# Cross-attention and feed-forward: tile remainders shared between VectorE and GpSimd, x normalised a slot later

## Chip, cores and metric

The kernel runs on one core of one Trainium2 chip. The metric is the device time in microseconds of one execution, the median over several. A core has a matrix engine (PE in the profile, its weight loads PEld), VectorE (DVE), ScalarE (ACT), GpSimd (POOL) and SyncE (SP). Here SP only issues DMAs.

## What is computed

Eight batches. `x` is 512 x 256 per batch, the context 1024 x 256, 16 heads of 64:

```python
x = x + xattn(layernorm(x), ctx, mask, Wq, Wkv, Wout, b_out)
x = x + ffn(layernorm(x), ln1_g, ln1_b, w1, b1, ln2_g, ln2_b, w2, b2)
# xattn: q = x Wq^T; k, v = split(ctx Wkv^T); per head softmax(mask(q k^T / 8)) v; then Wout, + b_out
# ffn:   layernorm, ternary(w1), + b1, gelu (erf), layernorm, ternary(w2), + b2
```

All of it is in float32.

## The kernel before

Three stages follow each other: a short first stage (the ternary weights and the first batch's normalised rows), the attention stage with about 1740 of the 2023 us, and the feed-forward stage. The change is in the attention stage alone.

**Steps and slots.** The attention stage is a loop of steps. A step is one quad (four heads) of one batch: 8 x 4 = 32 steps, with a step -1 ahead that prepares and two more behind that drain. `at = (batch, q)`, with q = 0 to 3. Each step has 16 slots. Each engine has its own program over the same slots, written out by hand, and they meet through semaphores alone. So an instruction waits behind all those that stand ahead of it on its own engine.

**PE's slot** (L751 to L773). First 16 transposes (L679) turn 128 x 512 of the probabilities of six slots ago into PSUM tile `t_ps`. Then six score matmuls (L695, L696) for the slot's 128 queries. Then, in 12 of the 16 slots, a unit (L641): a projection that makes a piece of q, k, v or of the output, for this step or a neighbour, as the table `UNITS` says. In the four slots 2, 6, 10 and 14 there is no unit; there the values (L711) multiply the transposed probabilities with v for one head. In slot 6, two transposes of a normalised tile of x (L770) stand between scores and values. Every slot's transposes wait until both halves of the last slot's `t_ps` have been copied out to `pt`: one half by ACT (L822), the other by DVE (L882).

**DVE's slot** (L884 to L943). The copy of its half of `t_ps` (L882); the mask bias and the row minimum of the scores (L913); the reciprocal of the row sums (L920). In the slots of the values, `burst` in the code, the copy stands behind these and behind the tile remainders (below), at L925. At the end of a slot stands what x needs: statistics in slot 0, their mean in slot 1, variance plus epsilon in slot 3, and in slot 4 the normalising itself (L942), which waits for GpSimd's power (L623).

**Tile remainders.** Float32 operands are multiplied as two parts, a rounded `hi` and a remainder `lo`. In the last step of a batch (q = 3) the next batch's operands are prepared from six tiles of 128 x 512: two of x (`xn`) and four of the context (`ctx`). ACT rounds two each in slots 2, 6 and 10 (L817), and DVE takes both remainders in the same slots (L924). Only two buffers (`raw_in`) hold them, so SP loads a tile once the one two places before it has its remainder (L435 to L450).

**GpSimd's slot** (L594 to L628). Weight splits in slots 1 (`wo`), 2 (`wq`), 5 (`wk`) and 10 (`wv`), each a rounding (L570) and a remainder (L573); in slot 12 (q = 3) and in slot 2 (q = 0) one half of the mask's bias (L600, L604); then the probabilities of the slot before times the reciprocal (L611); the remainder of a unit (L616); the value splits in slots 0 and 8; the power in slot 3; x plus the output bias (L628) in slot 4. PE's transposes of slots 2, 6, 10 and 14 wait for the L611 of GpSimd's slot two before.

**SP** issues the loads in a fixed order (L488 to L522). Two buffers `raw_w` take the weights in the order wq, wk, wv, wo; each load waits for the split of the weight that used its buffer before. `double_weights` copies a split weight to the other 64 partitions.

Of the kernel before, what the change touches and what calls it, by code (L numbers as in the profile page):

```python
# [55 lines left out]

X_STATS, X_MEAN, X_VAR, X_ADD, X_NORM = 0, 1, 3, 4, 4

# [7 lines left out]

WEIGHT_SPLITS = {1: ("wo", -1, 0), 2: ("wq", 1, 0), 5: ("wk", 1, 0), 10: ("wv", 1, 0)}
VALUE_SPLITS = {0: ("us", -1, 0), 8: ("us", -1, 1)}
TILE_SPLITS = {2: [("xn", 0), ("xn", 1)], 6: [("ctx", 0), ("ctx", 1)], 10: [("ctx", 2), ("ctx", 3)]}
PIECES = {"wo": 1, "wk": 1, "wq": 1, "wv": 1, "us": 2}  # L70
TILES_OF = {"xn": 2, "ctx": 4}
WEIGHTS = ("wq", "wk", "wv", "wo")
TILES_IN = [("xn", 0), ("xn", 1), ("ctx", 0), ("ctx", 1), ("ctx", 2), ("ctx", 3)]
RAW = 2
# [11 lines left out]
def valid(at, dn):  # L86

    return not isinstance(at[0], int) or 0 <= step(at) + dn < STEPS
# [15 lines left out]
def wait_step(eng, sem, at, per, off):  # L104

    wait(eng, sem, at[0], per * QUADS, per * at[1] + off)
# [7 lines left out]
def has_job(at, kind, dn):  # L114

    return valid(at, dn)
# [190 lines left out]
def attention_stage(nc, x, b_out, ctxT, mask, wq, wk, wv, wo, xnT, y):  # L307
# [4 lines left out]
    with ExitStack() as ctx:  # L312
# [42 lines left out]
        tile_hi = {k: sem(f"tile_hi_{k}") for k in TILES_OF}  # L355
        tile_split = {k: sem(f"tile_split_{k}") for k in TILES_OF}
        doubled = {w: sem(f"doubled_{w}") for w in ("wq", "wk", "wv")}
# [37 lines left out]
        def _(sp):  # L395
# [3 lines left out]
            def load_weights(at, kind, dn):  # L399
                if not valid(at, dn):  # L400
                    return
                if kind == "wq":
                    wait_step(sp, split["wv"], at, 2, 2 * dn)
                elif kind == "wk":
                    wait_step(sp, split["wo"], at, 2, 2 * dn - 2)
                elif kind == "wv":
                    wait_step(sp, split["wq"], at, 2, 2 * dn + 2)
                else:
                    if valid(at, 1):
                        wait_step(sp, split["wk"], at, 2, 4)  # L410
                    else:
                        wait_step(sp, split["wo"], at, 2, 0)
                w = {"wq": wq, "wk": wk, "wv": wv, "wo": wo}[kind]
                sp.dma_start(raw_w[:, WEIGHTS.index(kind) % 2], w[turn(at, dn)]).then_inc(loaded[kind], 16)

# [18 lines left out]
            def load_tile_in(at, kind, m):  # L434
                if not takes_tiles(at):  # L435
# [3 lines left out]
                before, m0 = TILES_IN[user]  # L439
                wait_batch(sp, tile_split[before], at, TILES_OF[before],  # L440
                           m0 + 1 + (TILES_OF[before] if p >= RAW else 0))
                dst = raw_in[:, p % RAW]
# [45 lines left out]
            def body(at):  # L488
# [22 lines left out]
                for kind, m in TILES_IN[RAW:2 * RAW]:  # L511
                    load_tile_in(at, kind, m)
                double_weights(at, "wq")
                load_weights(at, "wv", 1)
                double_weights(at, "wk")
                store_tile_of_y(at)
# [3 lines left out]
                double_queries(at, 1, 0)  # L520
                load_weights(at, "wo", 0)
                double_weights(at, "wv")  # L522
# [28 lines left out]
        def wait_tiles(eng, at, kind, dn, count):  # L551

            wait_batch(eng, tile_split[kind], at, TILES_OF[kind], count + TILES_OF[kind] * ((at[1] + dn) // QUADS))


        @block.gpsimd
        def _(pool):
# [34 lines left out]
            def body(at):  # L592
                b, q = at
                for s in range(SLOTS):  # L594
                    if s in WEIGHT_SPLITS and has_job(at, *WEIGHT_SPLITS[s][:2]):
                        split_weights(at, *WEIGHT_SPLITS[s])
                    if s == 12 and q == QUADS - 1 and valid(at, 1):
                        wait_batch(pool, mask_loaded, at, 16, 32)
                        wait_step(pool, masked, at, SLOTS, 0)
                        pool.tensor_scalar(mask_bias[:, 0], mask_raw[:], -MASKED, MASKED, ALU.mult,  # L600
                                           ALU.add).then_inc(bias_ready, 1)
                    if s == 2 and q == 0 and valid(at, 0):
                        wait_step(pool, masked, at, SLOTS, 0)
                        pool.tensor_scalar(mask_bias[:, 1], mask_raw[:], -MASKED, MASKED, ALU.mult,  # L604
                                           ALU.add).then_inc(bias_ready, 1)
# [7 lines left out]
                    if todo and todo[0] in "kq" and valid(at, todo[1]):  # L613
# [3 lines left out]
                                           halves(part(kind, m, k_hi, q_hi)).bitcast(F32), ALU.subtract)\  # L617
                            .then_inc(done[kind], 1)
                    if s in VALUE_SPLITS and has_job(at, *VALUE_SPLITS[s][:2]):
                        split_values(at, *VALUE_SPLITS[s])  # L620
# [243 lines left out]
        def _(dve):  # L864
# [19 lines left out]
            def body(at):  # L884
                for s in range(SLOTS):
# [31 lines left out]
                    if valid(at, de):  # L917
                        t = QT * ge + je
                        wait_step(dve, exped, at, SLOTS, SLOTS * de + t + 1)
                        dve.reciprocal(rinv[:, t:t + 1], rowsum[:, t:t + 1]).then_inc(inverted, 1)  # L920
                    for kind, m in TILE_SPLITS.get(s, []) if takes_tiles(at) else ():
                        src, hi, lo = tile_operands(kind, m)
                        wait_batch(dve, tile_hi[kind], at, TILES_OF[kind], TILES_OF[kind] + m + 1)
                        dve.tensor_tensor(lo, src, hi.bitcast(F32), ALU.subtract).then_inc(tile_split[kind], 1)  # L924
                    if burst and valid(at, dt):  # L925
# [396 lines left out]
```

## Time and profile before

| | |
|---|---|
| median of 3 runs | 2031.41 us (2030.7 to 2034.4) |
| the profiled execution | 2024.74 us |
| its span, first to last instruction | 2022.9 us |
| PE busy | 1895.6 us, 94% of the span |
| DVE busy | 1457.4 us, 72% |
| ACT busy | 1416.3 us, 70% |
| POOL busy | 1507.0 us, 74% |
| mean granted PE clock | 0.982 |

The profile shows one execution, so sums over its rows are set against 2024.74 us. A busy share is of the whole span; an idle time "<- DVE pt L882" is time in which the engine had nothing to do until that instruction of DVE signalled.

### The profile page before, as it was taken

The page shows a single profiled execution, that of the slowest core. Times are in us where ns is not written, and L with a number is a line of the kernel's source. Part 1 is how long each engine was busy: PE and PEld are TensorE (multiplying, and loading weights), DVE is VectorE, ACT ScalarE, POOL GpSimd, SP SyncE. Part 2 cuts the span into 40 slices and gives each one's busy share as a digit, 9 for nine tenths or more (in the row PEclk, how much of TensorE's full clock was granted, in tenths as well). Part 3 has the DMA queues.
Part 4 walks back from the last instruction along what each step waited for, and adds up shares of the span by engine and source line. Part 5 has one row for each costly group of instructions (what it writes and reads, how often), then busy time and mean ns, then how long its engine had stood idle before and what let it go on. Part 6 is the DMA issues. An engine that isn't in the chain of part 4 may idle for free. (4 is left out here: it accounts for less than half of the span.)

```text
span 2022.9 us, 58925 instructions
## 1 busy us (share of the span) xinstructions
PE 1895.6 (94%) x23772; PEld 1424.9 (70%) x23772; DVE 1457.4 (72%) x2966; ACT 1416.3 (70%) x2495; POOL 1507.0 (74%) x1383
## 2 busy tenths in 40 slices
PE   2899999999999999999999999999999999948998
PEld 1677677767777777777777777777777777626887
DVE  4577877777777767676777777777777677738996
ACT  2677777777777777777777777777777777716765
POOL 1677777787777777887777778877777778637885
PEclk7999999999999999999999999999999999978999
DMA  5433334343333433343324343333334333010100
GB/s 157 123 82 78 90 79 103 82 100 79 94 72 93 98 90 96 95 103 82 92 70 106 82 103 82 89 76 95 82 93 100 82 103 75 17 43 32 50 34 32
DMA packets 151589, 168.81 MB, mean 83 GB/s; under 512 B 77814, under 2 KB 100598, under 8 KB 151068
## 3 DMA queue, kind: packets, MB, share of 16 engines
q1 hardware_dynamic: 151276, 164.97, 32.6%
q8 instruction: 188, 3.08, 0.6%
q14 instruction: 77, 0.63, 0.1%
q0 software_dynamic: 48, 0.13, 0.1%
HBM read 63.33 MB, written 17.83 MB: 40 GB/s over the span
## 5 line engine op out<-in xcount | busy, mean ns | idle before, releaser
L611 POOL TENSOR_SCALAR probs<-probs,rinv 128x1024 f32<-128x1024 f32 x512 | 603.6, 1179 | 364.4 <-DVE rinv L920 363.6
L913 DVE CUSTOM_DVE_ANT_0 s_ps<-s_ps,mask_bias 128x1024 f32<-128x1024 f32 x512 | 629.9, 1230 | 139.8 <-PE s_ps L696 129.5
L851 ACT ACTIVATE probs<-s_ps,low 128x1024 f32<-128x1024 f32 x512 | 569.4, 1112 | 23.7 <-DVE low L913 23.7
L711 PE MATMUL m_ps<-pt,v_sb 128*64 128x512 f32 x2048 | 469.3, 600 | 0.9 <-DVE pt L882 0.9
L695 PE MATMUL s_ps<-k_hi,q_both 64*128 64x512 f32 x1024 | 442.0, 432 | 4.8 <-POOL k_lo L616 2.8
L696 PE MATMUL s_ps<-k_hi,q_both 64*128 64x512 f32 x1024 | 442.0, 432 | 0.0
L679 PEld LDWEIGHTS t_ps<-ident,probs 64*128 64x128 f32 x8192 | 314.6, 139 | 155.0 <-issue 143.3
L882 DVE COPY pt<-t_ps 128x512 f32<-128x512 f32 x512 | 349.5, 683 | 92.1 <-PE t_ps L679 84.4
L679 PE MATMUL t_ps<-ident,probs 64*128 64x64 f32 x8192 | 348.3, 224 | 43.7 <-DVE pt L882 39.1
L822 ACT ACTIVATE pt<-t_ps 128x512 f32<-128x512 f32 x512 | 306.1, 598 | 73.1 <-PE m_ps L711 34.1
L711 PEld LDWEIGHTS m_ps<-pt,v_sb 128*64 128x64 f32 x2048 | 135.9, 137 | 261.3 <-issue 260.9
L837 ACT ACTIVATE u_half<-m_ps 64x512 f32<-64x512 f32 x128 | 75.9, 593 | 221.4 <-PE m_ps L711 221.2
L898 DVE COPY u_raw<-m_ps 64x512 f32<-64x512 f32 x128 | 88.0, 688 | 194.9 <-PE m_ps L711 194.6
L641 PE MATMUL m_ps<-ctx_hi,wk_both 64*128 64x256 f32 x2048 | 207.2, 281 | 3.2 <-DVE ctx_lo L924 2.2
L695 PEld LDWEIGHTS s_ps<-k_hi,q_both 64*128 64x128 f32 x1024 | 193.3, 189 | 14.7 <-issue 4.5
L696 PEld LDWEIGHTS s_ps<-k_hi,q_both 64*128 64x128 f32 x1024 | 193.2, 189 | 8.2
L696 PE MATMUL s_ps<-k_lo,q_both 64*128 64x512 f32 x512 | 197.6, 386 | 0.0
L695 PE MATMUL s_ps<-k_lo,q_both 64*128 64x512 f32 x512 | 197.6, 386 | 0.0
L641 PE MATMUL m_ps<-wv_both,ctx_hi 64*128 64x256 f32 x2048 | 191.9, 281 | 0.1
L641 PEld LDWEIGHTS m_ps<-wv_both,ctx_hi 64*128 64x128 f32 x2048 | 172.5, 186 | 11.3 <-ACT unit_raw L801 3.1
L641 PEld LDWEIGHTS m_ps<-ctx_hi,wk_both 64*128 64x128 f32 x2048 | 173.4, 187 | 8.4 <-issue 2.4
L801 ACT ACTIVATE unit_raw<-m_ps 128x512 f32<-128x512 f32 x192 | 114.9, 598 | 89.0 <-PE m_ps L641 84.7
(139 smaller groups left out, 3935.3 us busy)
## 6 DMA issues: line engine op xcount, KB each, us to landing
q_both<-q_both SPq DMA_DIRECT2D x128, 256.0 KB, 3.8
wq_both<-wq_both SPq DMA_DIRECT2D x64, 256.0 KB, 4.8
wk_both<-wk_both SPq DMA_DIRECT2D x128, 128.0 KB, 3.2
wv_both<-wv_both SPq DMA_DIRECT2D x64, 256.0 KB, 5.1
raw_w<-in_wq SPq DMA_DIRECT2D x32, 256.0 KB, 5.5
raw_w<-in_wk SPq DMA_DIRECT2D x32, 256.0 KB, 2.6
raw_in<-in_ctxT SPq DMA_DIRECT2D x32, 256.0 KB, 4.6
raw_w<-in_wv SPq DMA_DIRECT2D x32, 256.0 KB, 5.6
```

Of the source, the lines that this page charges most:

```text
L611: pool.tensor_scalar(tile, tile, rinv[:, t:t + 1], 1.0, ALU.mult, ALU.mult).then_inc(normed, 1)
L641: last = pe.matmul(out(t), rows_in(w[rows]), rows_with(v[rows]), start=first, stop=final)
L679: last = pe.transpose(t_ps[:, h, col:col + DH], probs[rows, (QT * g + t) % (2 * QT), (2 * j + r) * P:(2 * j + r + 1) * P], ident[rows, rows])
L695: pe.matmul(s_ps[:, s % 2, low % 2], q[0:DH, g // 2, g % 2, qs], k[0:DH, low], start=first, stop=final)
L696: last = pe.matmul(s_ps[:, s % 2, high % 2], q[DH:P, g // 2, 1 - g % 2, qs], k[DH:P, high], start=first, stop=final)
L711: last = pe.matmul(out, now[:, g, 2 * j + r], chunk, start=j == 0, stop=j == QT - 1)
L801: act.activation(halves(unit_raw[:, place % 2]), m_ps[:, :, 0:KEYS], ACT.Copy, scale=1.0 if kind == "k" else -DH ** -0.5).then_inc(freed[k ...
L822: act.activation(pt[:, j, 0], t_ps[:, 0], ACT.Copy).then_inc(taken[0], 1)
L851: act.activation(probs[:, t % (2 * QT)], s_ps[:, t % 2], ACT.Exp, bias=low[:, t:t + 1], scale=-1.0, accum_out=rowsum[:, t:t + 1]).then_inc ...
L882: dve.tensor_copy(pt[:, j, 1], t_ps[:, 1]).then_inc(taken[1], 1)
L898: dve.tensor_copy(u_raw[own, gu // 2], m_ps[own, 0]).then_inc(u_ready, 1)
L913: dve.tensor_tensor_reduce(out=tile, in0=tile, in1=bias, scale=1.0, scalar=LARGEST, op0=ALU.add, op1=ALU.min, accum_out=low[:, s:s + 1]).t ...
```

## The change

Of the two remainders in slots 2, 6 and 10 of a batch's last step, the first stays on VectorE and the second goes to GpSimd in slots 3, 7 and 11, behind that slot's L611 and L616. In step -1 both stay on VectorE, the second one slot later. The statistics of x move from slots 0 and 1 to 1 and 2, its normalising from slot 4 to 5; variance, power and x plus bias stay in slots 3, 3 and 4. GpSimd splits `wo` in slot 7 instead of 1, makes the first half of the mask's bias in slot 13 instead of 12 and the second in slot 11 instead of 2. The raw buffers take the weights in the order wq, wk, wo, wv, so that their loads wait for other splits, and SP issues the load of `wo` ahead of the doubling of `wk` instead of at the end of its step. `tile_split` becomes one semaphore per tile.

```diff
-X_STATS, X_MEAN, X_VAR, X_ADD, X_NORM = 0, 1, 3, 4, 4
+X_STATS, X_MEAN, X_VAR, X_ADD, X_NORM = 1, 2, 3, 4, 5
-WEIGHT_SPLITS = {1: ("wo", -1, 0), 2: ("wq", 1, 0), 5: ("wk", 1, 0), 10: ("wv", 1, 0)}
+WEIGHT_SPLITS = {2: ("wq", 1, 0), 5: ("wk", 1, 0), 7: ("wo", -1, 0), 10: ("wv", 1, 0)}
+RESTS_BY_VECTOR = {2: ("xn", 0), 6: ("ctx", 0), 10: ("ctx", 2)}
+RESTS_BY_GPSIMD = {3: ("xn", 1), 7: ("ctx", 1), 11: ("ctx", 3)}
-WEIGHTS = ("wq", "wk", "wv", "wo")
+WEIGHTS = ("wq", "wk", "wo", "wv")
...
                 if kind == "wq":
+                    wait_step(sp, split["wo"], at, 2, -2)
+                elif kind == "wk":
                     wait_step(sp, split["wv"], at, 2, 2 * dn)
-                elif kind == "wk":
-                    wait_step(sp, split["wo"], at, 2, 2 * dn - 2)
                 elif kind == "wv":
-                    wait_step(sp, split["wq"], at, 2, 2 * dn + 2)
+                    wait_step(sp, split["wk"], at, 2, 2 * dn + 2)
+                elif valid(at, 1):
+                    wait_step(sp, split["wq"], at, 2, 4)
...
-                wait_batch(sp, tile_split[before], at, TILES_OF[before],
-                           m0 + 1 + (TILES_OF[before] if p >= RAW else 0))
+                wait_batch(sp, tile_split[before, m0], at, 1, 2 if p >= RAW else 1)
...
                 double_weights(at, "wq")
+                load_weights(at, "wo", -1)
+                double_weights(at, "wk")
                 load_weights(at, "wv", 1)
-                double_weights(at, "wk")
                 store_tile_of_y(at)
...
                 double_queries(at, 1, 0)
-                load_weights(at, "wo", 0)
                 double_weights(at, "wv")
...
-                    if s == 12 and q == QUADS - 1 and valid(at, 1):
+                    if s == 13 and q == QUADS - 1 and valid(at, 1):
...
-                    if s == 2 and q == 0 and valid(at, 0):
+                    if s == 11 and q == 0 and valid(at, 0):
...
+                    if s in RESTS_BY_GPSIMD and takes_tiles(at) and not is_first(at):
+                        kind, m = RESTS_BY_GPSIMD[s]
+                        src, hi, lo = tile_operands(kind, m)
+                        wait_batch(pool, tile_hi[kind], at, TILES_OF[kind], TILES_OF[kind] + m + 1)
+                        pool.tensor_tensor(lo, src, hi.bitcast(F32), ALU.subtract).then_inc(tile_split[kind, m], 1)
...
-                    for kind, m in TILE_SPLITS.get(s, []) if takes_tiles(at) else ():
-                        src, hi, lo = tile_operands(kind, m)
-                        wait_batch(dve, tile_hi[kind], at, TILES_OF[kind], TILES_OF[kind] + m + 1)
-                        dve.tensor_tensor(lo, src, hi.bitcast(F32), ALU.subtract).then_inc(tile_split[kind], 1)
+                    for rests in (RESTS_BY_VECTOR, RESTS_BY_GPSIMD) if is_first(at) else (RESTS_BY_VECTOR,):
+                        if s in rests and takes_tiles(at):
+                            kind, m = rests[s]
+                            src, hi, lo = tile_operands(kind, m)
+                            wait_batch(dve, tile_hi[kind], at, TILES_OF[kind], TILES_OF[kind] + m + 1)
+                            dve.tensor_tensor(lo, src, hi.bitcast(F32), ALU.subtract).then_inc(tile_split[kind, m], 1)
```

## Rows read from the trace of the kernel before

**Rows 1.** Windows, one batch: length, then busy us of each engine, clock, DMA.

```profile
664.20:880.13 215.93, 210.56 (x2825) 157.24 (x2824) 157.85 (x311) 159.64 (x291) 169.04 (x154) 1.00 0.37 89
```

**Rows 2.** PE's waits, 200 to 1560 us: total us, times, longest us.

```profile
PE t_ps L679 <- DVE pt L882: 33.1, 27, 1.9
```

**Rows 3.** Timeline of PE, a step with q = 3: start, us, idle before and releaser.

```profile
433.57 3.65 PE L711 MATMUL m_ps<-pt,v_sb 128*64 128x512 f32 x16
438.33 0.71 PE L679 MATMUL t_ps<-ident,probs 64*128 64x64 f32 x16 [1.11 <-DVE pt L882]
...
448.26 3.65 PE L711 MATMUL m_ps<-pt,v_sb 128*64 128x512 f32 x16
453.81 0.71 PE L679 MATMUL t_ps<-ident,probs 64*128 64x64 f32 x16 [1.90 <-DVE pt L882]
...
463.20 3.65 PE L711 MATMUL m_ps<-pt,v_sb 128*64 128x512 f32 x16
...
477.32 3.65 PE L711 MATMUL m_ps<-pt,v_sb 128*64 128x512 f32 x16
```

**Rows 4.** Timeline of PE, a step with q = 1.

```profile
315.25 3.65 PE L711 MATMUL m_ps<-pt,v_sb 128*64 128x512 f32 x16
...
328.24 3.65 PE L711 MATMUL m_ps<-pt,v_sb 128*64 128x512 f32 x16
...
337.22 0.66 PE L679 MATMUL t_ps<-ident,probs 64*128 64x64 f32 x16
...
340.17 0.71 PE L679 MATMUL t_ps<-ident,probs 64*128 64x64 f32 x16
...
341.56 0.44 PE L770 MATMUL m_ps<-ident,x_n 128*128 128x128 f32 x2
341.93 3.65 PE L711 MATMUL m_ps<-pt,v_sb 128*64 128x512 f32 x16
```

**Rows 5.** Timeline of PE, a step with q = 0.

```profile
490.31 3.65 PE L711 MATMUL m_ps<-pt,v_sb 128*64 128x512 f32 x16
...
503.47 0.71 PE L679 MATMUL t_ps<-ident,probs 64*128 64x64 f32 x16 [1.13 <-DVE pt L882]
...
505.23 3.65 PE L711 MATMUL m_ps<-pt,v_sb 128*64 128x512 f32 x16
```

**Rows 6.** Remainders L924: by source (ns min/median/max), then two pairs, timeline, q = 3.

```profile
L924 DVE TENSOR_TENSOR xn_lo<-raw_in,xn_hi x16: 684/694/1766, 37.1 to 1514.1; 128x512 fp32r<-128x512 f32 x16
...
435.21 2.38 DVE L924 TENSOR_TENSOR xn_lo<-raw_in,xn_hi 128x512 fp32r<-128x512 f32 x2 [0.21 <-ACT xn_hi L817]
...
450.99 2.07 DVE L924 TENSOR_TENSOR ctx_lo<-raw_in,ctx_hi 128x512 fp32r<-128x512 f32 x2 [1.69 <-ACT ctx_hi L817]
```

**Rows 7.** Timeline of ACT, slot 6 of the q = 3 step.

```profile
450.33 0.63 ACT L817 ACTIVATE ctx_hi<-raw_in 128x512 fp32r<-128x512 f32 x1 [1.50 <-DMA raw_in<-in_ctxT]
```

**Rows 8.** Timeline of DVE, slots 4 and 5 of the q = 1 step.

```profile
337.14 0.16 DVE L920 RECIPROCAL rinv<-rowsum 128x1 f32<-128x1 f32 x1
338.31 1.16 DVE L942 TENSOR_SCALAR x_n<-x_row,x_mv,x_rstd 128x256 f32<-128x256 f32 x1 [1.02 <-POOL x_rstd L623]
339.40 0.67 DVE L882 COPY pt<-t_ps 128x512 f32<-128x512 f32 x1
```

**Rows 9.** Timeline of POOL: slots 1 and 4 of q = 1; slot 2 of q = 0.

```profile
329.89 1.27 POOL L573 TENSOR_TENSOR wo_lo<-raw_w,wo_hi 128x512 fp32r<-128x512 f32 x1
...
338.20 1.12 POOL L611 TENSOR_SCALAR probs<-probs,rinv 128x1024 f32<-128x1024 f32 x1
339.30 1.31 POOL L616 TENSOR_TENSOR k_lo<-unit_raw,k_hi 128x512 fp32r<-128x512 f32 x1
...
496.38 1.04 POOL L604 TENSOR_SCALAR mask_bias<-mask_raw 128x1024 bf16<-128x1024 uint8 x1
```

**Rows 10.** Timeline of SP's queue, the first two loads of context tiles, q = 3.

```profile
444.27 1.70 SPq L446 DMA_DIRECT2D raw_in<-in_ctxT  x2
```

**Rows 11.** PE's waits, 0 to 200 us: the longest of the preparing step's projections.

```profile
PE m_ps L641 <- DMA wq_both<-wq_both: 5.3, 1, 5.3
```

More of the change, by code:

```diff
@@ L355, in attention_stage @@
         tile_hi = {k: sem(f"tile_hi_{k}") for k in TILES_OF}
-        tile_split = {k: sem(f"tile_split_{k}") for k in TILES_OF}
+        tile_split = {(k, m): sem(f"tile_split_{k}{m}") for k, m in TILES_IN}
         doubled = {w: sem(f"doubled_{w}") for w in ("wq", "wk", "wv")}
@@ L402, in load_weights @@
                 if kind == "wq":
+                    wait_step(sp, split["wo"], at, 2, -2)
+                elif kind == "wk":
                     wait_step(sp, split["wv"], at, 2, 2 * dn)
-                elif kind == "wk":
-                    wait_step(sp, split["wo"], at, 2, 2 * dn - 2)
                 elif kind == "wv":
-                    wait_step(sp, split["wq"], at, 2, 2 * dn + 2)
-                else:
[L409 to L412, printed above, removed]
+                    wait_step(sp, split["wk"], at, 2, 2 * dn + 2)
+                elif valid(at, 1):
+                    wait_step(sp, split["wq"], at, 2, 4)
+                else:
+                    wait_step(sp, split["wo"], at, 2, -2)
                 w = {"wq": wq, "wk": wk, "wv": wv, "wo": wo}[kind]
@@ L551, in wait_tiles @@
         def wait_tiles(eng, at, kind, dn, count):
-            wait_batch(eng, tile_split[kind], at, TILES_OF[kind], count + TILES_OF[kind] * ((at[1] + dn) // QUADS))
+            for m in range(count):
+                wait_batch(eng, tile_split[kind, m], at, 1, 1 + (at[1] + dn) // QUADS)
         @block.gpsimd
```

## Prediction, made before the changed kernel was run

> **What bounds the kernel now.** I read the page's shares first, then the windows of single batches, PE's waits, PE's timeline step by step, and last the timelines of DVE, ACT, POOL and SP around each wait. In one batch of 215.93 us PE is busy 210.56, POOL 169.04, ACT 159.64, DVE 157.85, at a granted clock of 1.00 [rows 1]. So the attention stage is PE's, and nothing but PE's work and PE's gaps sets its length. The gaps have one cause: all 27 of PE's waits in 1360 us, 33.1 us in sum, are for DVE's copy of `t_ps` [rows 2]. They lie in four places per batch: slots 3, 7 and 11 of the q = 3 step, each behind the values of a slot with tile remainders (1.11, 1.90 and about 1.05 us) [rows 3], and slot 6 of the q = 0 step (1.13 us) [rows 5]. The other engines' waits cost nothing by themselves.
>
> Beside the listed waits there is a hidden one. The distance between two of PE's value blocks is 12.99 us where nothing disturbs it (315.25 to 328.24) [rows 4]. From slot 2 to slot 6 it is 13.69; the transposes of x explain 0.37 of that (341.56 to 341.93), and 0.28 more is that slot 6 begins 2.95 us behind slot 5 instead of 2.67 [rows 4]. DVE shows why: it finishes slot 4 at 337.30, idles 1.02 us for GpSimd's power, takes 1.16 us for `x_n`, and only then copies `t_ps`, until 340.07 [rows 8]; PE starts at 340.17. So every step pays 0.28 us, though no wait is listed. The distance from slot 2 to 6 without it is 13.69 - 0.28 = 13.41.
>
> **The change part by part.** *Tile remainders.* DVE now does both in front of the copy: 2.38 and 2.07 us for a pair. The median of one is 0.69, the longest 1.77 [rows 6], so in a pair one stood still, by the timeline while POOL ran its `wo` remainder. With the second gone DVE is ready 0.7 to 1.7 us sooner. In slots 2 and 10 the waits are 1.11 and 1.05, so they go. What is late next is ACT's half: there it copies before the values end, so nothing. Distances of q = 3: 14.69 from slot 2 to 6 against 13.41 (1.28), and 14.12 from slot 10 to 14 against 12.99 (1.13) [rows 3]. Seven batches: 7 x 2.41 = 16.9 us.
>
> In slot 6 the chain starts earlier: ACT's rounding waited 1.50 us for the DMA [rows 7], since SP issued the two context loads only at 444.27 [rows 10], behind the query copies, which wait for GpSimd's q remainder of slot 2. It ended near 442.9, 1.3 us of issuing ahead of them. Now it ends some 2.4 us sooner, as `wo` has left slot 1: its remainder is 1.27 us [rows 9], a half of that is my estimate for its rounding, and the pair on DVE held it up 0.5 more. The first load then goes out near 441.8. The second must wait for the moved remainder in GpSimd's slot 3: from 440.5, L611 takes 1.12 us and the remainder 1.3, so 443.0. Before, the second went out at about 445.1 (half of the issue pair's 1.70). Both land about 2 to 3 us sooner, while PE is 1.2 us sooner, so ACT should have copied 0.2 us or more before PE asks. Of the 33.1 us in rows 2, some 7.8 belong to slot 3, 7.3 to slot 11 and 6 x 1.13 = 6.8 to q = 0, which leaves 11.2 for slot 7. A value distance shows 0.05 more than its wait (463.20 - 448.26 - 12.99 = 1.95 against 1.90) [rows 3], so 11.6 us in seven batches.
>
> *x a slot later.* The power is ready long before slot 5, and the copy of slot 5 no longer stands behind `x_n`. That removes the 0.28 in the q = 1 and 2 steps and the last step's: 17 x 0.28 = 4.8 us. In q = 0 the mask's 1.04 us in GpSimd's slot 2 [rows 9] made the power, and with it PE, 1.1 us later; its distance is 14.92 (490.31 to 505.23) [rows 5], against 13.41: 1.51 us in eight batches, 12.1 us.
>
> The price is a new wait. `x_n` now stands at the end of DVE's slot 5, 2.66 us behind that slot's start on PE, and PE asks for it at its slot 6, 2.67 + 1.39 = 4.06 us behind the start. So 1.40 us are free. `x_n` took 1.16 us from 338.31 and ended 0.15 us behind the L611 that POOL had begun at 338.20 [rows 8, 9]: it waited for one POOL instruction, and the next one in POOL's queue, begun at 339.30, didn't hold it. The longest POOL instruction there is 1.31 us [rows 9]. Bounds: 0 us, and 1.31 + 0.15 - 1.40 = 0.06 us by one such wait; two in a row would make it 1.3. I take 0.05 in each of 32 steps: 1.6 us. Queued behind `x_n` is only DVE's slot 6, whose scores come later.
>
> *What GpSimd takes.* Three remainders of about 1.3 us per batch, and `wo` in slot 7. POOL is busy 169 of 215.9 us; 173 of 209.6 is 83%. Locally: PE's slot 6 needs the L611 of GpSimd's slot 4. Behind the extra remainder (443.0) come the power, by rows 8 and 9 about half a microsecond, and that L611's 1.12: 444.65. PE's slot 6 begins at 446.5 now (448.26 - 0.37 - 1.39) and at 445.2 then, so 0.5 us to spare. The k unit of slot 13 needs the last context remainder (slot 11), by my count 1.4 us ahead. Slots 7 and 8 had over 4 us of POOL idle. The bound on the bad side is 1.3 us in one or two slots of q = 3, 7 x 1.3 = 9 us each. I take 7 x 0.2 = 1.4 us for what is left of slots 7 and 11, mostly the DMA of the second context tile.
>
> A page speaks against this part. The Trainium skill (GPSIMD Engine Reference, section Engine selection) says to put elementwise work on VectorE and calls GPSIMD about twice as slow for two inputs. The trace agrees: 1.27 against 0.69 us [rows 6, 9]. By that rule alone the move would cost 7 x 3 x 0.6 = 12 us; by PE's waits it costs nothing, since POOL's time lies beside PE's.
>
> *Weights and loads.* Each weight still has its buffer and lands some slots ahead: `wo` goes out behind the copies of `wq` and is split some 8 us later, `wv` goes out near slot 6 for slot 10. I count 0. In the preparing step `wv` waits for the split of `wk` and `x_n` comes two slots of issue later; the wait that ends last there is for the copies of `wq`, 5.3 us [rows 11]. Bounds -1 and +3 us, value +0.4. The mask in slots 11 and 13 lies in idle time: 0.
>
> **Sum.** Gains 16.9 + 11.6 + 4.8 + 12.1 = 45.4; costs 1.6 + 1.4 + 0.4 = 3.4. Net 42 us: 2024.74 - 42 = 1982.7 for a profiled execution. The median of the runs lies 6.67 us above the profiled one, and I keep that distance: 1989.4.
>
> **Rivals.** *A: the waits shrink and don't go.* The second context tile lands late, or ACT's two roundings in front of its copy take DVE's place in slot 6, and `x_n` still costs PE 0.2 us. For it: ACT's DMA wait in rows 7 and a margin of 0.2 us in my count. Against: both loads go out earlier. Price: 7 x 1.0 + 32 x 0.2 = 13 us more, so 2003.
>
> *B: GpSimd gives it back (no change to slightly faster).* The remainders push L611 past PE's transposes in slots 6 and 14 and the split of the last tile past slot 13, 1.3 us each, and DVE's remainder stands still for POOL's. 7 x 3 x 1.3 = 27 us, with A's 13 us on top: about 2029. For it: POOL ran without idle through slots 0 to 6 of q = 3. Against: `wo` has left just that stretch.
>
> *C: slower.* `x_n` is held not by one POOL instruction but by POOL's whole unbroken run, as in slots 4 and 5 L616, L628, the `wk` split and L611 follow each other, some 5 us. Then PE's slot 6 waits about 2 us in all 32 steps (five less the 1.40 free and less what POOL has done by then): 64 us, against 45.4 of gains, so 2031.41 + 19 + 1.8 = 2052. It decides from 1.4 us of delay per step on. Against: in rows 8 and 9 `x_n` ended 0.15 us behind the first. The Trainium skill (GPSIMD Engine Reference, section Key points) says that GpSimd shares its SBUF interfaces with VectorE and contends with its two-port and two-input instructions; the 1.16 us of `x_n` fit that.
>
> *D: the stalls are not DVE's order but something equal behind it*, such as ACT's half: 2031. Against: the idle of PE ends 0.1 us behind DVE's copy in each place.
>
> **Chances.** The forecast 0.73, A 0.14, B 0.05, C 0.05, D 0.03. A measurement of this kernel can tell about 0.2% (4 us) from no change. Faster: forecast, A and half of B, 0.90; same: the other half of B and D, about 0.05; slower: 0.05. The range takes the forecast (gains in full and no cost, 2031.41 - 45.4 - about 2 of scatter = 1983, or 1 less where the preparing step gains) and A with part of its own bounds: 1982 to 2008.
>
> **What would show each step.** Right: PE's waits for L882 between 200 and 1560 us fall from 27 to a few, with under 3 us; distances from slot 2 to 6 near 13.4 in all steps; a batch near 209.6 us; the `[...]` of L942 has no wait for L623. Wrong: a wait of L770 for L942 (C or A); waits of L679 for POOL's L611 or for ACT's L822 in q = 3 (B, A); a batch over 212 us. If the batches are 209.6 long and the whole is not 42 us shorter, the preparing step was mis-sized.

## The result: 1981.5 us, and the profile after

The changed kernel takes 1981.54 us (median of 6 runs, 1978.51 to 1983.9) against 2031.14 us before (6 runs beside it, 2029.38 to 2034.4). The ratio is 0.9754, with a 95% interval of 0.9741 to 0.9766: 49.6 us less. The forecast was 1989.4, 42 us less, in a range from 1982 to 2008. So the direction was right, the gain was 7.6 us larger than forecast, and the time lies half a microsecond below the range. The profiled execution of after took 1983.9 us (span 1982.1).

PE's waits between 200 and 1560 us, where before has the 27 waits of [rows 2], have no row in this profile of after at all. The batch window that answers to [rows 1], with the same columns:

```profile
437.73:647.30 209.57, 209.45 (x2825) 156.53 (x2825) 153.42 (x308) 159.11 (x292) 171.30 (x158) 1.00 0.37 93
```

PE is busy 209.45 of 209.57 us: next to nothing is left there to take away. POOL has 2.3 us more work than in [rows 1] (three remainders come in; the rest gets shorter or moves), DVE 4.4 less. Timeline of PE in the step with q = 3, beside [rows 3]:

```profile
424.37 3.65 PE L717 MATMUL m_ps<-pt,v_sb 128*64 128x512 f32 x16
427.95 0.71 PE L685 MATMUL t_ps<-ident,probs 64*128 64x64 f32 x16
...
436.03 0.66 PE L685 MATMUL t_ps<-ident,probs 64*128 64x64 f32 x16
...
437.37 0.44 PE L776 MATMUL m_ps<-ident,x_n 128*128 128x128 f32 x2
437.73 3.65 PE L717 MATMUL m_ps<-pt,v_sb 128*64 128x512 f32 x16
441.51 0.71 PE L685 MATMUL t_ps<-ident,probs 64*128 64x64 f32 x16
...
450.91 3.65 PE L717 MATMUL m_ps<-pt,v_sb 128*64 128x512 f32 x16
454.50 0.72 PE L685 MATMUL t_ps<-ident,probs 64*128 64x64 f32 x16
...
463.91 3.65 PE L717 MATMUL m_ps<-pt,v_sb 128*64 128x512 f32 x16
```

No brackets are left. The distances between the value blocks are 13.36, 13.18 and 13.00 us, where [rows 3] have 14.69, 14.94 and 14.12. Slot 3's transposes follow 3.58 us behind the start of the values (427.95 - 424.37), slot 7's 3.78 us: 0.2 us too small for the list. Timelines of ACT, DVE and POOL in the same step, slots 2 to 7:

```profile
438.85 0.63 ACT L823 ACTIVATE ctx_hi<-raw_in 128x512 fp32r<-128x512 f32 x1 [0.91 <-DMA raw_in<-in_ctxT]
439.81 0.63 ACT L823 ACTIVATE ctx_hi<-raw_in 128x512 fp32r<-128x512 f32 x1 [0.33 <-DMA raw_in<-in_ctxT]
...
426.01 0.99 DVE L932 TENSOR_TENSOR xn_lo<-raw_in,xn_hi 128x512 fp32r<-128x512 f32 x1 [0.21 <-ACT xn_hi L823]
...
436.03 0.56 DVE L950 TENSOR_SCALAR x_n<-x_row,x_mv,x_rstd 128x256 f32<-128x256 f32 x1
...
439.51 1.25 DVE L932 TENSOR_TENSOR ctx_lo<-raw_in,ctx_hi 128x512 fp32r<-128x512 f32 x1 [0.72 <-ACT ctx_hi L823]
440.68 0.68 DVE L888 COPY pt<-t_ps 128x512 f32<-128x512 f32 x1
...
432.27 1.29 POOL L624 TENSOR_TENSOR xn_lo<-raw_in,xn_hi 128x512 fp32r<-128x512 f32 x1
433.51 0.55 POOL L629 TENSOR_TENSOR x_rstd<-x_var,half 128x1 f32<-128x1 f32 x1
434.05 1.13 POOL L612 TENSOR_SCALAR probs<-probs,rinv 128x1024 f32<-128x1024 f32 x1
```

DVE's copy in slot 6 ends at 441.36, and PE's transposes start 0.15 us behind it, at 441.51. So DVE is still last there, by 0.2 us: its remainder took 1.25 us, and it began late because ACT had waited 0.91 us for the first context tile. The steps are 52.34 us long; two with q = 3 are 52.52 for this reason, and one is 52.49, where the remainder of slot 10 took 1.56 us. `x_n` no longer waits for the power (no bracket). The moved remainder delays POOL's L612 to 435.18, and PE's slot 6 needs it at 436.03: 0.85 us to spare.

### The profile page after: what moved, and what is told of

The parts are those of the page before. It is cut to its first block and busy times, and to the rows that moved or that the text cites. A ratio compares the mean times of both kernels' runs of the same rounds, so it can differ in the third digit from the quotient of the medians.

```text
span 1982.1 us, 59019 instructions
## 1 busy us (share of the span) xinstructions
PE 1888.2 (95%) x23772; PEld 1419.1 (72%) x23772; DVE 1425.6 (72%) x2945; ACT 1412.1 (71%) x2495; POOL 1523.3 (77%) x1404
## 5 line engine op out<-in xcount | busy, mean ns | idle before, releaser
L612 POOL TENSOR_SCALAR probs<-probs,rinv 128x1024 f32<-128x1024 f32 x512 | 596.6, 1166 | 301.6 <-DVE rinv L926 296.8
```

Source lines behind the costliest of these rows:

```text
L612: pool.tensor_scalar(tile, tile, rinv[:, t:t + 1], 1.0, ALU.mult, ALU.mult).then_inc(normed, 1)
```

## Experiments

The *loop* below is the time from the transposes of x in step 1 to the last ones, 29 steps later, read from PE's timeline. A step's length is the distance between two of these. The waits are PE's between 200 and 1560 us. The kernel before has a median between 2031.07 and 2032.83 us beside the timed experiments.

### Both kernels once more

Nothing is edited. In the first profiles the loop is 1562.61 us before and 1518.32 after: 44.3 us less, of a total of 49.6. So about 5 us of the gain do not show in the loops of this pair of profiles.

> The kernel before, unchanged, to see where its profiled execution and its timed ones part. The profiles put the gain at 2024.74 - 1983.9 = 40.8 us, the medians at 49.6. Theory S (scatter outside the loop): the first profiled execution of before was a fast draw; another one lies at 2029 to 2034 us, its batches are again 215.9 us long, and the difference of 5 to 9 us stands in the preparing step, the draining steps or the feed-forward stage, where the granted clock changes. Rival P (the profiler): profiled executions of before are always near 2025 while timed ones are near 2031; then the distance of 6.7 us is a property of profiling before, and after lacks it.

> The changed kernel, unchanged. Theory S: time 1978 to 1984 us, batches of 209.5 us, and a spread between its executions that comes from the draining steps and the feed-forward stage alone. Rival P: profiled and timed executions agree within 3 us, as in the first profile.

Before: 2033.24 us (12 runs, 2029.44 to 2035.91), ratio 1.0002 (0.9992 to 1.0011). Its profile took 2030.52 us, and its loop 1567.04, which is 4.4 more than in the first profile. After: 1982.41 us (5 runs), ratio 0.9753 (0.9738 to 0.9768), loop 1519.83. One step of before_again is 59.45 us long; the same step of the first profile is 56.8. In windows around it (length, busy us of PE, PEld, DVE, ACT and POOL, clock, DMA share, GB/s), and in PE's and ACT's timelines there:

```profile
884.00:888.00 4.00, 1.85 (x10) 0.39 (x6) 2.54 (x3) 2.61 (x5) 3.39 (x3) 1.00 1.16 210
888.00:892.00 4.00, 3.33 (x33) 3.22 (x35) 2.74 (x4) 1.69 (x3) 0.00 (x0) 0.60 0.90 186
...
888.67 1.08 PE L679 MATMUL t_ps<-ident,probs 64*128 64x64 f32 x16 [2.83 <-DVE pt L882]
...
884.76 0.63 ACT L817 ACTIVATE ctx_hi<-raw_in 128x512 fp32r<-128x512 f32 x1 [2.00 <-DMA raw_in<-in_ctxT]
```

The wait of the same batch in the first profile of before:

```profile
885.53 0.71 PE L679 MATMUL t_ps<-ident,probs 64*128 64x64 f32 x16 [1.74 <-DVE pt L882]
```

Read upwards: the context tile landed later (ACT waited 2.00 us for it, 0.83 in that batch of the first profile), the wait of slot 7 was 2.83 us instead of 1.74, and behind it the granted clock stood at 0.60 over 4 us, that is for most of them at the lower level, 1.2 GHz. The transposes take 1.08 us instead of 0.71. (1 - 0.60) x 4.00 is 1.6 us and the longer wait 1.09: together 2.7, against the step's 2.65. The first profile of before has no such stretch in the loop.

Two more executions of before, and a third run of after, ask how often this happens.

> The kernel before once more, one profiled execution. Theory C (stretches of lower granted clock inside the loop, behind PE's longest waits, make what the first profile lacked): its time minus about 2.7 us per such stretch in the loop comes to 2025 to 2028 us. Rival S (scatter in the preparing step, the drain and the feed-forward stage): the time varies with those parts and no stretches stand in the loop.

> As the look before it: theory C, between 0 and 4 stretches of lower clock in the loop, each behind a wait of PE in slot 7 of q = 3, and the loop longer by about 2.7 us for each; rival S, the loop as long as in the first profile, 1562.6 us between the x transposes of steps 1 and 31, within 1 us.

> The changed kernel beside the one with x in its old slots, on the same chip. Theory C: again 1979 to 1985 us, and no stretch of lower clock in the loop.

| execution | time | loop | PE's waits for DVE's copy | half-clock stretches in the loop |
|---|---|---|---|---|
| before, first profile | 2024.74 | 1562.61 | 33.1 | 0 |
| before_again | 2030.52 | 1567.04 | 35.3 | 1 |
| before_look2 | 2031.78 | 1568.57 | 36.2 | 2 |
| before_look3 | 2035.41 | 1569.21 | 35.0 | 3 |
| after | 1983.9 | 1518.32 | none | 0 |
| after_again | 1980.05 | 1519.83 | none | 0 |
| after_third | 1984.49 | 1520.27 | none | 0 |

After_third has a median of 1982.86 us, ratio 0.9749 (0.9729 to 0.9769). The last of the three stretches of before_look3, with the wait ahead of it, window as above:

```profile
1538.04 0.71 PE L679 MATMUL t_ps<-ident,probs 64*128 64x64 f32 x16 [1.75 <-DVE pt L882]
...
1540.00:1544.00 4.00, 4.00 (x51) 3.92 (x50) 1.84 (x5) 2.27 (x5) 1.12 (x1) 0.63 0.60 159
```

Here the wait was an ordinary 1.75 us, of which the first profile has several without a stretch. Against that first profile the listed waits and 1.6 us for each stretch nearly add up: before_look2 has 3.1 + 3.2 = 6.3 us (its loop is 6.0 longer), before_look3 1.9 + 4.8 = 6.7 (6.6), and before_again 2.2 + 1.6 = 3.8 (4.4; small waits listed as "issue" add 1.0).

The three later profiles of before have a mean loop of 1568.3 us, the three of after 1519.5. The difference is 48.8, close to the whole 49.6; with all four profiles of before it is 47.4. The missing 5 us were in the first profile of before, which had caught the shortest loop of four.

The two later profiles of after have three waits of PE that the first lacks, of 0.6 us each, for `x_n` in slot 6 of q = 3. One of them in after_again:

```profile
1064.34 1.83 DVE L950 TENSOR_SCALAR x_n<-x_row,x_mv,x_rstd 128x256 f32<-128x256 f32 x1
1065.41 0.61 POOL L571 TENSOR_SCALAR wk_both<-raw_w 128x512 fp32r<-128x512 f32 x1
1066.32 0.41 PE L776 MATMUL m_ps<-ident,x_n 128*128 128x128 f32 x2 [0.57 <-DVE x_n L950]
```

`x_n` began while POOL was at `k_lo` (L617), stood still through x plus bias (L634) as well, and ended at 1066.17, 0.15 us behind the rounding of `wk`: the third POOL instruction, and not the first. In after and after_again the `x_n` of the q = 3 steps begins 0.9 us behind L617 and ends 0.15 us behind the first, the second or the third POOL instruction, after about 0.55, 1.25 or 1.83 us; PE waits only in the last case.

### One part alone

**Only the remainders to GpSimd.** Before, with `RESTS_BY_VECTOR`, `RESTS_BY_GPSIMD`, their code and one `tile_split` per tile as in the change; x, wo, mask and weight order stay.

> Before, with only the second remainders moved to GpSimd's slots 3, 7 and 11. My theory (PE waits for DVE's copy behind the pair): the waits in slots 3 and 11 go (16 us less those 0.28 us per step that x costs, which stay), slot 7 shrinks but keeps something, since `wo` still delays GpSimd and so the loads: 20 to 28 us faster than before. Rival B (GpSimd gives it back): under 15 us, with waits of PE for POOL's multiplication in q = 3. Rival D: 0.

2021.56 us, ratio 0.9945 (0.9931 to 0.9958), loop 1557.34. PE's waits, its timeline in q = 3, and those of DVE and POOL:

```profile
PE t_ps L686 <- DVE pt L889: 20.1, 13, 1.9
...
448.05 0.85 PE L686 MATMUL t_ps<-ident,probs 64*128 64x64 f32 x16 [1.91 <-DVE pt L889]
...
446.21 1.15 DVE L951 TENSOR_SCALAR x_n<-x_row,x_mv,x_rstd 128x256 f32<-128x256 f32 x1 [2.82 <-POOL x_rstd L630]
447.27 0.67 DVE L889 COPY pt<-t_ps 128x512 f32<-128x512 f32 x1
...
444.28 1.31 POOL L625 TENSOR_TENSOR xn_lo<-raw_in,xn_hi 128x512 fp32r<-128x512 f32 x1
445.54 0.56 POOL L630 TENSOR_TENSOR x_rstd<-x_var,half 128x1 f32<-128x1 f32 x1
```

The waits of slots 3, 7 and 11 are gone, but in slot 6 there is a new one of 1.91 us: the remainder stands ahead of the power on POOL, DVE's `x_n` waits 2.82 us for it, the copy stands behind `x_n`, and PE behind the copy. The wait of q = 0 stays. Four of the seven new waits, which all took 1.9 us, were followed by a half-clock stretch (0.57 from 448 to 452 us). The remainders alone bring 10 us, half of the least that was expected.

**Only x a slot later.**

```diff
-X_STATS, X_MEAN, X_VAR, X_ADD, X_NORM = 0, 1, 3, 4, 4
+X_STATS, X_MEAN, X_VAR, X_ADD, X_NORM = 1, 2, 3, 4, 5
```

> Before, with only x moved: statistics in slots 1 and 2, normalising in slot 5. My theory: the 0.28 us per step and the whole 1.51 us of the q = 0 steps go, and x costs PE nothing in slot 6: 15 to 18 us faster. Rival C: PE waits in slot 6 for the normalising: slower than before. If the 0.28 us are not DVE's, only the 8 x 1.2 us of q = 0 go: 10 us.

2023.73 us, ratio 0.9962 (0.9949 to 0.9975), loop 1557.56. The steps with q = 1 fall from 52.67 to 52.33 us, so the hidden 0.28 us of each step was real. But only 8 us came where 15 to 18 were expected. In q = 0 a new wait takes part of the place of the old one, and the waits of slot 7 grew from 11.3 us in sum to 14.4, the longest 3.0, with two half-clock stretches:

```profile
PE t_ps L679 <- DVE pt L882: 29.5, 21, 3.0
PE t_ps L679 <- POOL probs L611: 2.6, 6, 0.4
```

**Only wo: split in slot 7, load earlier, weight order as in the change** (SP's lines not shown).

```diff
-WEIGHT_SPLITS = {1: ("wo", -1, 0), 2: ("wq", 1, 0), 5: ("wk", 1, 0), 10: ("wv", 1, 0)}
+WEIGHT_SPLITS = {2: ("wq", 1, 0), 5: ("wk", 1, 0), 7: ("wo", -1, 0), 10: ("wv", 1, 0)}
-WEIGHTS = ("wq", "wk", "wv", "wo")
+WEIGHTS = ("wq", "wk", "wo", "wv")
```

> Before, with only the split of `wo` moved from GpSimd's slot 1 to 7 and the loads ordered for it. Second theory (GpSimd's lateness in slots 1 to 4 is behind most of it): the power is ready for slot 4, so the 0.28 us per step go and most of the 1.1 us in q = 0; in q = 3 the pair on DVE costs what it cost in the kernel with both remainders on DVE (0.73, 1.28 and 1.04 us). Together 24 to 30 us faster than before, no lower clock in the loop. First theory, by the prediction's parts: this edit alone is worth 0 by itself, at most 5 us through the earlier context loads.

1999.68 us, ratio 0.9844 (0.983 to 0.9858), loop 1533.97. This was the surprise: the part that the prediction counted at 0 brings 33 us alone, more than the two others together. PE's waits, PE in q = 3, DVE in slot 4 of q = 1 beside [rows 8], and ACT in slot 6 of q = 3 beside [rows 7]:

```profile
PE t_ps L678 <- DVE pt L881: 14.9, 21, 1.4
...
436.46 0.71 PE L678 MATMUL t_ps<-ident,probs 64*128 64x64 f32 x16 [0.73 <-DVE pt L881]
...
450.04 0.71 PE L678 MATMUL t_ps<-ident,probs 64*128 64x64 f32 x16 [0.17 <-DVE pt L881]
...
336.38 0.40 DVE L941 TENSOR_SCALAR x_n<-x_row,x_mv,x_rstd 128x256 f32<-128x256 f32 x1
...
446.29 0.63 ACT L816 ACTIVATE ctx_hi<-raw_in 128x512 fp32r<-128x512 f32 x1
```

With `wo` out of slot 1, POOL is early with everything in slots 2 to 5. The power is there before DVE asks, `x_n` takes 0.40 us instead of a 1.02 us wait and 1.16 us, and the 0.28 us of each step and the q = 0 wait are gone with x still in slot 4 and the mask still in slot 2. In slot 7 the wait falls from 1.90 to 0.17 us (in one batch it is 1.41) with both remainders still on DVE. SP's loads wait for the query copies and these for POOL's q remainder, so the context tiles come earlier too: SP issues them 5.6 us ahead of slot 6's values instead of 4.0, and ACT no longer waits for the first. The split, the load and the order of the weights moved together here; what each is worth alone was not measured.

### One part undone

**x back in slots 0, 1 and 4.**

```diff
-X_STATS, X_MEAN, X_VAR, X_ADD, X_NORM = 1, 2, 3, 4, 5
+X_STATS, X_MEAN, X_VAR, X_ADD, X_NORM = 0, 1, 3, 4, 4
```

> The changed kernel with x back in slots 0, 1 and 4. If the late power was due to `wo` and the mask on GpSimd (my second theory), the power is now ready at slot 4 in any case, `x_n` takes under 1.2 us there and PE loses at most 0.3 us in 7 steps: 0 to 2 us slower than after. If x's own place was what cost 0.28 us per step (as the prediction counted it), 5 to 9 us slower than after.

> The changed kernel with x back in slots 0, 1 and 4, again, beside the changed kernel. If the moved `wo` alone makes the power ready for slot 4, the place of x is worth nothing: within 2 us of the changed kernel. If x in slot 5 costs PE its rare waits of 0.6 us in slot 6, this one is 1 to 3 us faster; if slot 5 is of use, 2 us or more slower.

1980.04 us, ratio 0.9744 (0.9729 to 0.9759), and in the second run 1981.21, ratio 0.9752 (0.9732 to 0.9773), beside 0.9749 of after_third on the same chip. Loops 1518.55 and 1518.47, no wait of PE. So beside the other parts the move of x brings nothing; without it the 0.6 us waits of after_again and after_third are absent too. `x_n` by its source line (ns min/median/max), first after_x4:

```profile
L950 DVE TENSOR_SCALAR x_n<-x_row,x_mv,x_rstd x32: 393/397/1161, 38.8 to 1639.8; 128x256 f32<-128x256 f32 x32
```

then after:

```profile
L950 DVE TENSOR_SCALAR x_n<-x_row,x_mv,x_rstd x32: 409/739/1247, 41.1 to 1640.3; 128x256 f32<-128x256 f32 x32
```

In slot 4 it now mostly runs undisturbed (the median is 0.40 us); in slot 5 it meets POOL's instructions again, and takes 0.34 us more at the median, at a place that mostly has room.

**Both remainders back on DVE**, as `TILE_SPLITS` had them; all else as after.

> The changed kernel with both remainders again on DVE in slots 2, 6 and 10. My theory: PE's waits for DVE's copy come back in slots 3, 7 and 11 of q = 3, somewhat smaller than before since `wo` no longer collides in slot 1 (0.5, 1.2 and 0.5 us): 10 to 18 us slower than after. Clock theory (a long wait of PE lets the granted clock fall to its lower level for a while): wherever a wait of 1.5 us or more stays, stretches of half clock appear in the loop and add 2 to 3 us each. If GpSimd's share did not matter: same as after.

2002.91 us, ratio 0.986 (0.9841 to 0.9879), loop 1540.46. Three waits per batch, 0.73, 1.28 and 1.04 us, are back, and no half-clock stretch:

```profile
PE t_ps L680 <- DVE pt L883: 21.3, 21, 1.3
```

21.3 us of waits and 21 us of time (2002.91 against 1981.5 to 1982.9), more than the 10 to 18 expected.

**wo back in slot 1**, with its old load and weight order (SP's lines not shown).

```diff
-WEIGHT_SPLITS = {2: ("wq", 1, 0), 5: ("wk", 1, 0), 7: ("wo", -1, 0), 10: ("wv", 1, 0)}
+WEIGHT_SPLITS = {1: ("wo", -1, 0), 2: ("wq", 1, 0), 5: ("wk", 1, 0), 10: ("wv", 1, 0)}
-WEIGHTS = ("wq", "wk", "wo", "wv")
+WEIGHTS = ("wq", "wk", "wv", "wo")
```

> The changed kernel with `wo` and the loads as before. Second theory: in q = 3 GpSimd is 2 us later in slot 4, with the remainder of slot 3 ahead, and PE's slot 6 waits for its multiplication: 7 x 1.5 to 2.3 us, 10 to 20 us slower than after, and stretches of lower clock behind some of the waits. First theory: GpSimd's slots have room, 0 to 3 us slower.

> The changed kernel with `wo` and the loads as before, again. Its first profile had 1991.0 us, its timed executions 1996.7 to 2000.0. Theory C: this look lies at 1991 plus 2 to 3 us per stretch of lower clock in the loop, behind the waits for GpSimd in slot 6. Rival S: no stretch in the loop, the excess in other stages. Rival W: the loop is longer without a lower clock, by longer waits.

> As the look before it: theory C, 1991 us plus 2 to 3 us per stretch of lower clock in the loop; rival S, the excess in the preparing step, the drain or the feed-forward stage; rival W, longer waits in the loop at full clock.

1997.95 us (1991.02 to 2000.03), ratio 0.9832 (0.9819 to 0.9846). PE's waits and PE in q = 3 in its first profile, and POOL there:

```profile
PE t_ps L686 <- POOL probs L613: 8.4, 7, 1.2
...
441.01 0.71 PE L686 MATMUL t_ps<-ident,probs 64*128 64x64 f32 x16 [1.20 <-POOL probs L613]
...
437.96 1.29 POOL L625 TENSOR_TENSOR xn_lo<-raw_in,xn_hi 128x512 fp32r<-128x512 f32 x1
439.22 0.54 POOL L630 TENSOR_TENSOR x_rstd<-x_var,half 128x1 f32<-128x1 f32 x1
439.76 1.11 POOL L613 TENSOR_SCALAR probs<-probs,rinv 128x1024 f32<-128x1024 f32 x1
```

This is the prediction's rival B: the remainder does push L611 (here L613) past PE's slot 6, by 1.20 us in 7 batches. In the change it doesn't, because `wo` has left the stretch ahead of it. But the first profile, 1991.02, lies 7 us below the median. Two more profiled executions took 1995.84 and 1993.81 us, with loops of 1532.41 and 1533.36 instead of 1528.19, and again no half-clock stretch; the added row is another wait:

```profile
PE m_ps L777 <- DVE x_n L951: 3.2, 10, 0.3
```

and 4.5 us in 14 in the third. All three still lie below the median; what the timed runs lost beyond them no profile shows. So a profile that lies low can also be one whose small waits happened to be absent.

**Mask back in slots 12 and 2.**

```diff
-                    if s == 13 and q == QUADS - 1 and valid(at, 1):
+                    if s == 12 and q == QUADS - 1 and valid(at, 1):
...
-                    if s == 11 and q == 0 and valid(at, 0):
+                    if s == 2 and q == 0 and valid(at, 0):
```

> The changed kernel with the mask's bias made in slots 12 and 2 as before. Second theory: without `wo` GpSimd catches up by slot 4 of q = 0 in spite of the mask's 1.04 us, so 0 to 2 us slower than after. If the mask's place is what made the 12 us of q = 0, then 5 to 12 us slower.

1987.64 us, ratio 0.9785 (0.977 to 0.98), loop 1524.25: about 6 us, where the prediction counted 0. PE's waits, and ACT in slot 12 of q = 3:

```profile
PE m_ps L717 <- ACT unit_raw L807: 3.0, 7, 0.8
...
468.89 0.60 ACT L807 ACTIVATE unit_raw<-m_ps 128x512 f32<-128x512 f32 x1 [1.48 <-POOL k_lo L617]
```

POOL has one more remainder in slot 11, then the mask's 1.05 us, then `k_lo`; ACT can't refill `unit_raw` before that, and PE's values wait for ACT. So the mask had to move because the remainder came. The loop is 4.8 us longer than the mean of after's three, and these waits are 3.0 of it (three waits of 0.6 us for `x_n` are there as in after_again). What the mask in slot 2 of q = 0 adds to the rest was not separated.

### How much room there is

**`x_n` late by four statistics of DVE**, a dummy ahead of it in every step.

```diff
+                        for r in range(4):
+                            dve.bn_stats(spare[:, r], x_row[:])
```

> The changed kernel with four more statistics of the same row (result unused, about 1.4 us) ahead of the normalising in slot 5. Tests the room of 1.40 us that the prediction gave the new wait. If it holds, `x_n` starts just where PE asks for it and PE waits in slot 6 for the rest of one GpSimd instruction, 0.3 to 1.4 us in every step: 10 to 40 us slower than after. If the room is larger than counted, under 5 us.

2017.41 us, ratio 0.9928 (0.9914 to 0.9941). PE's waits, then DVE and PE in q = 1:

```profile
PE m_ps L776 <- DVE x_n L952: 29.9, 25, 1.4
...
337.64 1.39 DVE L949 BATCH_NORM_STATS2 spare<-x_row 128x6 f32<-128x256 f32 x4
338.94 1.40 DVE L952 TENSOR_SCALAR x_n<-x_row,x_mv,x_rstd 128x256 f32<-128x256 f32 x1
...
340.49 0.41 PE L776 MATMUL m_ps<-ident,x_n 128*128 128x128 f32 x2 [1.43 <-DVE x_n L952]
```

`x_n` begins at 338.94, 1.30 us behind the start of the statistics, and is itself stretched to 1.40 us; it ends at 340.34, and PE starts 0.15 us behind. Without the wait PE would have asked at 339.06. The statistics began at 337.64, where after's `x_n` begins, so PE asks 1.42 us behind that: the prediction's room of 1.40 us. It also shows the price of a late `x_n`, on which rival C rests: some 35 us for up to 1.4 us per step. Rival C's mechanism it does not show: here `x_n` ended behind the one POOL instruction that it met.

**A stall put back ahead of the copy in slot 6 of q = 3**, four and ten statistics long.

```diff
+                    if s in (6,) and takes_tiles(at) and not is_first(at):
+                        for r in range(4):
+                            dve.bn_stats(spare[:, r], bout[:])
```

> The changed kernel with four small VectorE instructions (statistics of a constant row, result unused) ahead of the copy in slot 6 of q = 3, which makes PE wait about 1 us there in 7 batches. Wait theory: 7 x 1.0 = 7 us slower than after, no stretch of lower clock. Clock theory: the same, as 1 us is among the waits that before had in slots 3 and 11 without a stretch behind them.

> The same with ten such instructions: PE waits about 3 us in slot 7 of q = 3. Wait theory: 7 x 3.1 = 22 us slower than after, the loop's granted clock stays at 1.00. Clock theory: in most of the seven places a stretch of 3.4 us at half clock follows, 2.7 us each, so 30 to 41 us slower than after.

Four: 1987.67 us, ratio 0.9787 (0.9771 to 0.9803). Of the seven waits of 1 us that were expected only two came, 1.0 us in sum; in the batch at 442 us the remainder ahead of the statistics took 0.67 us instead of 1.25, and so they fitted. Six waits of 0.6 us are for a stretched `x_n`, as in after_again. So the run with four doesn't test the price of a stall of 1 us. Ten: 2000.87, ratio 0.9852 (0.9837 to 0.9867), its profile 1996.46. PE of the second, and the window around the wait:

```profile
PE t_ps L685 <- DVE pt L888: 16.2, 7, 2.3
...
447.58 0.71 PE L685 MATMUL t_ps<-ident,probs 64*128 64x64 f32 x16 [2.31 <-DVE pt L888]
...
440.00:450.00 10.00, 7.69 (x84) 4.53 (x82) 8.72 (x19) 6.10 (x12) 8.71 (x9) 1.00 0.98 216
```

Seven waits of 2.3 us, longer than the 1.90 us of before, and the clock stays at 1.00 behind all of them. So a wait of this length is not enough for a fall. The profile's 16.2 us of waits agree with its loop (1534.51, 16.2 more than after's); the timed runs lie 4.4 us above it, and what they lost there no profile shows.

## Why the prediction was right in its sum and wrong in its size

**What bounds the kernel** held. PE was the bound, its waits were the gain, and after their end little else came forward. None of the rivals A, B, C and D came with its price. But the prediction's own sign of being wrong, a wait of L770 for L942 (here L776 for L950), stands in two of after's three profiles: three waits of 0.6 us, in which `x_n` was held by three POOL instructions and not by one. So the step "it waited for one POOL instruction, and the next one ... didn't hold it" does not hold in general; rival C's mechanism occurred in a short form and cost 1.8 us instead of 64. Rival B was shown to exist behind its condition (after_wo_back).

**The loop's sum** held. Gains of 45.4 less 3.0 of costs inside the loop make 42.4; the first two profiles give 44.3, and their whole times 40.8 against the 42 of the sum. The cost of `x_n` was about the right size (1.6 forecast; nothing in the first profile, 1.7 and 1.8 us in after_again and after_third), though as three waits of 0.6 us and not as 0.05 in each step. Slots 7 and 11 keep 0.2 us in three batches of seven (1.4 forecast). What is left there is DVE's remainder, which starts behind the first context tile, and not, as the prediction put it, the DMA of the second: ACT's copy of slot 6 is done before DVE's. Distances near 13.4, a batch of 209.57 and no wait of `x_n` for the power came as listed.

**The step that failed** is the last one of the sum: "The median of the runs lies 6.67 us above the profiled one, and I keep that distance". The distance was no fixed surplus. It was time that the later executions of before lost in the loop and the first one didn't: 4.4 to 6.6 us in three later profiles, in part longer waits of slot 7 and in part one to three stretches at half clock behind them. Both belong to the waits that the change removes, so they go too: of after's three profiles one lies 2.4 us under its median and the two others 2.4 and 1.6 over it; none lies 6.67 under. With a distance near 0, the prediction's own sum gives 1982.7, within 1.2 us of the result. That the first profile of before had the shortest loop of four was chance; to take its distance as a constant was the error. Seen from the medians, the 42 us were too small a gain for a typical execution of before, in which the same waits cost more: 2031.41 less the 48.8 us of the later profiles is 1982.6. The low end counted "about 2 of scatter" for the whole question, which is how the time came to lie just outside it. (It has a slip besides: 2031.41 - 45.4 - 2 is 1984.0 and not 1983.)

**The terms were put to the wrong parts.** "*x a slot later*: 4.8 + 12.1" was right as a stall, but its root lies further back. The stall is a late power. GpSimd had the `wo` split ahead of it, and the move of `wo`, counted at 0, cures it without any move of x (before_wo, after_x4). Nor was it the mask in q = 0: in before_wo the mask is still in slot 2, and the wait is gone. A part of slot 7's 11.6 us is also `wo`'s: the wait fell to 0.17 us in before_wo. I had seen the link, as the prediction lets ACT start earlier "as `wo` has left slot 1", but drew it for one slot instead of for all of POOL's following instructions. "The mask ... lies in idle time: 0" asked where the mask goes, not what its staying would cost beside the new remainder: 6 us. That the sum came out in spite of this is owed to the change itself, which carries all the parts at once: whichever of them ends a stall, the same microseconds are gained. A forecast for the remainders alone, by the same terms, would have said 27 us and been given 10.

| part | forecast | alone | undone beside the others |
|---|---|---|---|
| remainders to GpSimd | 28.5 - 1.4 | 10 | 21 |
| x a slot later | 16.9 - 1.6 | 8 | 0 |
| wo and weight order | 0 | 33 | 16 |
| mask | 0 | not tried | 6 |

The two last columns don't add up to the same sum, since both `wo` and x cure the same stall, and the remainders only pay once GpSimd has the room.

**GpSimd as the slower engine.** A remainder takes it 1.29 to 1.31 us against 0.69 on DVE [rows 6], and the prediction weighed this against the rule of the Trainium skill (GPSIMD Engine Reference, section Engine selection) to prefer VectorE for elementwise work. Here taking the rule costs 21 us (after_pairs_dve), since PE waits for DVE and not for POOL; where POOL is the one waited for, in after_wo_back, 8.4 us of waits for POOL come in their place, and with them the kernel loses 16 us to after.

**Preparing step.** Forecast at a cost of 0.4. From the start to the transposes of x in step 1 the four profiles of before take 125.76 to 127.38 us, the three of after 123.34, 123.41 and 126.33: on the mean a gain of 2.3 us, in ranges that overlap. All that lies outside the loop takes 462.1 to 466.2 us before (mean 463.8) and 460.2 to 465.6 after (mean 463.3).

**What stays open.** Why the clock falls behind some waits and not behind others: falls were seen only in before, before_rests and before_x5, all with waits of 1.9 us or more in the loop, and not in after_stall3 with seven of 2.3. One fall of before_look3 stands behind a wait of 1.75, while the first profile of before has waits of 1.73 to 1.90 in six batches and no fall. So the length of the wait does not decide it. That the stretches went with the waits rests on a count: none in the loop in thirteen profiles of kernels with no wait above 1.5 us (after and after_wo_back three times each, after_x4 twice, before_wo, after_pairs_dve, after_stall1, after_mask_back, after_xn_late), six in the four of before. It is no mechanism. Open too is why the same `x_n` is held by one POOL instruction in most steps and by two or three in some, and what the split of `wo`, its load and the order of the weights are worth each.

## What to carry to other kernels

Where an engine works in order, a stall on the bound engine is traced not to the instruction that released it but back to the first place where a feeding engine fell behind; here moving one 1.9 us split out of slot 1, with its load, ended or shortened stalls in slots 4, 6 and 7. A saving and the time that it is taken from belong to the same execution: the distance from one profile to the median is itself made of waits and clock, so a change that removes the waits may remove it as well, and a second and third profile of the kernel before tell how large it is. An instruction can be moved to an engine that is slower at it as long as nobody waits for it there, but then the other things in that engine's slots have to be moved out of its way.

## What the runs showed of the hardware

- DVE and POOL hold each other up. `x_n` takes 0.40 us alone and 0.54 to 1.40 beside one POOL instruction, ending 0.15 us behind it; but in after_again it took 1.83 us and ended 0.15 us behind the third in a row. One remainder takes DVE 0.69 us alone and 0.99 or 1.25 in after's slots 2 and 6.
- The same program's loop differs by 6.6 us between executions (1562.61 to 1569.21 in before), by how late the context tiles land in slot 6 and whether the clock falls behind the wait. Without long waits five profiles lie within 1.95 us (1518.32 to 1520.27).
- One stretch at half clock, behind a wait of 2.83 us, cost 1.6 us of PE's time and was by that some 3.2 us long, in an engine that was busy 97% of the batch [rows 1]. Other such stretches stood behind waits of 1.75 to 2.97 us, and none behind seven waits of 2.3 in after_stall3.
